# Joining the two low-half subtractions of an expert layer, and signalling less often

## The diff under test

The two subtractions of `lo1` become one over both halves, at the place of the second half's; so do those of `lo2`. ScalarE signals a layer once, after its second half. The exponentials of the router, the router's weights and the one-hot rows also signal once for several operations; one-hot rows after the first ring are covered by the count of additions. VectorE's own steps that nobody waits for do not signal. No computation is changed.

```diff
             def exps(g):
...
                 for i in range(GS[g]):
-                    nc.scalar.activation(ew[:, i, :], lg[:, i, :], ACT.Exp, bias=nmx[:, i:i + 1],
-                                         accum_out=es[:, i:i + 1]).then_inc(s["ex_ready"], 1)
+                    ins = nc.scalar.activation(ew[:, i, :], lg[:, i, :], ACT.Exp, bias=nmx[:, i:i + 1],
+                                               accum_out=es[:, i:i + 1])
+                ins.then_inc(s["ex_ready"], 1)
 
...
                 nc.scalar.activation(h1[:, e % 2, 0, h, 0:w], PA[:, h, 0:w], ACT.Relu, bias=sh, scale=sc)
-                nc.scalar.activation(PA[:, h, 0:w], PA[:, h, 0:w], ACT.Relu, bias=sh,
-                                     scale=sc).then_inc(s["z1_ready"], 1)
+                ins = nc.scalar.activation(PA[:, h, 0:w], PA[:, h, 0:w], ACT.Relu, bias=sh, scale=sc)
+                if h == 1:
+                    ins.then_inc(s["z1_ready"], 1)
 
...
                 nc.scalar.activation(h2[:, e % 2, 0, h, 0:w], PB[:, h, 0:w], ACT.Relu, bias=sh, scale=sc)
-                nc.scalar.activation(PB[:, h, 0:w], PB[:, h, 0:w], ACT.Relu, bias=sh,
-                                     scale=sc).then_inc(s["z2_ready"], 1)
+                ins = nc.scalar.activation(PB[:, h, 0:w], PB[:, h, 0:w], ACT.Relu, bias=sh, scale=sc)
+                if h == 1:
+                    ins.then_inc(s["z2_ready"], 1)
 
...
                     ins = V.tensor_scalar(onehot[:, k % SLOTS, :], iota_row[:], srel[:, k:k + 1], None, ALU.is_equal)
-                ins.then_inc(s["oh_ready"], 1)
+                return ins
 
...
                     for p in range(2 * blk - 6, min(2 * blk - 4, RING)):
-                        onehots(p)
+                        onehots(p).then_inc(s["oh_ready"], 1)
             dve.wait_ge(s["sched_pe"], 6 + NBLK)
...
             def own(ins, wait=True):
-                ins.then_inc(s["own"], 1)
-                count[0] = count[0] + 1
                 if wait:
+                    ins.then_inc(s["own"], 1)
+                    count[0] = count[0] + 1
                     dve.wait_ge(s["own"], count[0])
...
             def router(g):
                 T = GS[g]
-                dve.wait_ge(s["ex_ready"], FIRST[g + 1])
+                dve.wait_ge(s["ex_ready"], g + 1)
                 own(V.reciprocal(er[:, 0:T], es[:, 0:T]))
...
                 own_at[g] = count[0]
-                V.tensor_tensor(w3[:, 0:T, EX:2 * EX], wn[:, 0:T, :], wh[:, 0:T, :], ALU.subtract).then_inc(s["w_ready"], 1)
+                V.tensor_tensor(w3[:, 0:T, EX:2 * EX], wn[:, 0:T, :], wh[:, 0:T, :], ALU.subtract)
                 for i in (0, 2):
-                    V.tensor_copy(w3[:, 0:T, i * EX:(i + 1) * EX], wh[:, 0:T, :]).then_inc(s["w_ready"], 1)
+                    ins = V.tensor_copy(w3[:, 0:T, i * EX:(i + 1) * EX], wh[:, 0:T, :])
+                ins.then_inc(s["w_ready"], 1)
 
...
 
-            def lo1(x, h):
+            def lo1(x):
                 e, w = x % EX, GS[x // EX] * P
-                dve.wait_ge(s["z1_ready"], 2 * x + h + 1)
-                V.tensor_tensor(h1[:, e % 2, 1, h, 0:w], PA[:, h, 0:w], h1[:, e % 2, 0, h, 0:w],
+                dve.wait_ge(s["z1_ready"], x + 1)
+                V.tensor_tensor(h1[:, e % 2, 1, :, 0:w], PA[:, :, 0:w], h1[:, e % 2, 0, :, 0:w],
                                 ALU.subtract).then_inc(s["lo1_ready"], 1)
 
-            def lo2(x, h):
+            def lo2(x):
                 e, w = x % EX, GS[x // EX] * P
-                dve.wait_ge(s["z2_ready"], 2 * x + h + 1)
-                V.tensor_tensor(h2[:, e % 2, 1, h, 0:w], PB[:, h, 0:w], h2[:, e % 2, 0, h, 0:w],
+                dve.wait_ge(s["z2_ready"], x + 1)
+                V.tensor_tensor(h2[:, e % 2, 1, :, 0:w], PB[:, :, 0:w], h2[:, e % 2, 0, :, 0:w],
                                 ALU.subtract).then_inc(s["lo2_ready"], 1)
...
             maxima(0)
-            for h in range(2):
-                lo1(0, h)
+            lo1(0)
 
...
                     add_pair(p)
-                if x + 1 < EX * G:
-                    lo1(x + 1, 0)
                 if after and e == 6:
...
                 if x + 1 < EX * G:
-                    lo1(x + 1, 1)
+                    lo1(x + 1)
                 if after and e == 5:
...
                     add_pair(p)
-                lo2(x, 0)
                 if two and e == DUE - 1:
...
                     router(g)
-                lo2(x, 1)
+                lo2(x)
                 if e == 0:
...
                     pe.wait_ge(s["select"], NBLK + 2)
-                pe.wait_ge(s["oh_ready"], p + 1)
+                if p < RING:
+                    pe.wait_ge(s["oh_ready"], p + 1)
+                else:
+                    pe.wait_ge(s["acc_done"], 2 * max(p - RING, 4) + 2)
                 evicted(("E", p))
...
             def weights_T(g):
-                pe.wait_ge(s["w_ready"], g * 3 + 3)
+                pe.wait_ge(s["w_ready"], g + 1)
                 for i in range(GS[g]):
...
                 if x >= 1:
-                    pe.wait_ge(s["lo1_ready"], 2 * x + (h - 1))
+                    pe.wait_ge(s["lo1_ready"], x)
                 n = 0
...
                 if h == 0:
-                    pe.wait_ge(s["z1_ready"], 2 * x + 2)
-                    pe.wait_ge(s["lo1_ready"], 2 * x + 2)
+                    pe.wait_ge(s["z1_ready"], x + 1)
+                    pe.wait_ge(s["lo1_ready"], x + 1)
                 if x >= 1:
-                    pe.wait_ge(s["lo2_ready"], 2 * x + (h - 1))
+                    pe.wait_ge(s["lo2_ready"], x)
                 n = 0
...
                     return
-                pe.wait_ge(s["z2_ready"], 2 * x + 2)
-                pe.wait_ge(s["lo2_ready"], 2 * x + 2)
+                pe.wait_ge(s["z2_ready"], x + 1)
+                pe.wait_ge(s["lo2_ready"], x + 1)
                 evicted(("L", x, half))
...
```

## What the kernel has to compute

```python
agg = jax.ops.segment_sum(x[edge_col], edge_row, num_segments=N_NODES)   # 100000 edges
h = agg + (1.0 + EPS) * x
out = (h @ W1 + b1) @ W2 + b2                                            # x = x + out
...
w = jax.nn.softmax(feat @ Wr + br, axis=-1)                              # 8 experts
h = jax.nn.relu(_bn(jnp.einsum('bfd,edh->bfeh', x, W1) + b1, g1, be1, m1, v1))
h = jax.nn.relu(_bn(jnp.einsum('bfeh,ehk->bfek', h, W2) + b2, g2, be2, m2, v2))
y = jnp.einsum('bfeh,ehd->bfed', h, Wo) + bo
return jnp.einsum('bfed,fe->bfd', y, w)                                  # x = x + this
```

## Where the time went without the edit

| | |
|---|---|
| median of three runs | 1382.89 us (1382.33 to 1383.77) |
| the profiled execution | 1382.07 us, span 1380.2 us |
| TensorE (PE) busy | 1215.1 us (88%) |
| VectorE (DVE) busy | 1189.5 us (86%), 3472 instructions |
| ScalarE (ACT) busy | 881.2 us (64%) |
| GpSimd (POOL) busy | 807.9 us (59%), 864 instructions |

### Its profile

One profiled execution on the slowest core, in us unless ns is written; L12 is line 12 of the kernel. 1 busy time (PEld: TensorE's weight loads), 2 busy tenths in 40 slices (PEclk: granted clock), 3 DMA queues, 4 the chain that ended last, 5 costly groups with the idle time before them and its releaser, 6 DMA issues.

```text
span 1380.2 us, 25939 instructions
## 1 busy us (share of the span) xinstructions
PE 1215.1 (88%) x8191; PEld 819.5 (59%) x8191; DVE 1189.5 (86%) x3472; ACT 881.2 (64%) x1627; POOL 807.9 (59%) x864
## 2 busy tenths in 40 slices
PE   2967888767788787999999999999999999999997
PEld 2855665355566555556656666665566667676665
DVE  9999998876889788898898989899898899898865
ACT  7888644465566545666566665756557676767685
POOL 2100001777777777777777777777777777777100
PEclk9977999998999999999999999999999999999999
DMA  9500113634343343433434344343433434343100
GB/s 285 174 1 31 62 52 99 218 106 121 105 125 105 115 121 106 132 103 114 128 107 135 108 120 122 106 136 104 127 116 106 132 104 131 104 129 109 48 12 13
DMA packets 82235, 150.86 MB, mean 109 GB/s; under 512 B 16855, under 2 KB 55034, under 8 KB 82100
## 3 DMA queue, kind: packets, MB, share of 16 engines
q0 software_dynamic: 39840, 108.84, 27.4%
q1 hardware_dynamic: 42260, 40.36, 9.1%
HBM read 129.87 MB, written 19.27 MB: 108 GB/s over the span
## 4 chain that ended last, share of the span: by engine, by line
PE 39%; POOL 23%; DVE 16%; issue 10%; DMA 8%; ACT 3%; DVEq 1%; ACTq 0%; POOLq 0%
POOL gbuf L541 23%; PE PB L1564 10%; PE PA L1548 9%; DMA gbuf<-xn_hilo,dsti 8%; DVE zz L832 5%; DVE zz L833 4%; PE PL L1582 4%; PE PN L1582 3%; PE PT L1582 3%; DVE acc L1066 1%; PE PN L1497 1%; PE PT L1497 1%; PE PL L1497 1%; PE PT L1498 1%; PE PN L1498 1%
## 5 line engine op out<-in xcount | busy, mean ns | idle before, releaser
L541 POOL DMA_INDIRECT gbuf<-xn_hilo,dsti x830 | 793.5, 956 | 450.2 <-issue 228.8
L1548 PE MATMUL PA<-yT,wsplit 128*128 128x512 f16 (+3 forms) x1440 | 294.9, 343 | 1.2 <-DVE h L1162 1.2
L1564 PE MATMUL PB<-h,wsplit 128*128 128x512 f16 (+3 forms) x1440 | 292.5, 341 | 0.0
L738 ACT ACTIVATE h<-PB,bnt,bns 128x512 f16<-128x512 f32 (+3 forms) x240 | 167.7, 699 | 185.1 <-PE PB L1564 182.0
L727 ACT ACTIVATE h<-PA,bnt,bns 128x512 f16<-128x512 f32 (+3 forms) x240 | 167.3, 697 | 182.7 <-PE PA L1548 182.3
L1548 PEld LDWEIGHTS PA<-yT,wsplit 128*128 128x128 f16 x1440 | 137.5, 99 | 89.3 <-issue 3.0
L1564 PEld LDWEIGHTS PB<-h,wsplit 128*128 128x128 f16 x1440 | 137.5, 98 | 86.6 <-issue 1.5
L997 DVE TENSOR_SCALAR onehot<-iota_row,srel 128x128 f16<-128x128 f16 x830 | 181.5, 274 | 0.0
L1168 DVE TENSOR_TENSOR h<-PB,h 128x512 f16<-128x512 f32 (+3 forms) x240 | 140.5, 588 | 46.9 <-ACT PB L739 45.8
L739 ACT ACTIVATE PB<-PB,bnt,bns 128x512 f32<-128x512 f32 (+3 forms) x240 | 159.6, 665 | 0.0
L728 ACT ACTIVATE PA<-PA,bnt,bns 128x512 f32<-128x512 f32 (+3 forms) x240 | 159.4, 664 | 0.0
(11 more groups left out here) (246 smaller groups left out, 1847.1 us busy)
## 6 DMA issues: line engine op xcount, KB each, us to landing
gbuf<-xn_hilo,dsti POOLq DMA_INDIRECT x830, 2.8
xt<-x_whole_bins SPq DMA_DIRECT2D x49, 128.0 KB, 2.7
out<-xt SPq DMA_DIRECT2D x49, 128.0 KB, 2.6
acc<-in_x SPq DMA_DIRECT2D x4, 1536.0 KB
x_whole_bins<-acc SPq DMA_DIRECT2D x4, 1536.0 KB, 12.0
xn_hilo<-xt SPq DMA_DIRECT2D x24, 256.0 KB, 2.1
h<-in_L_ffn_W SPq DMA_DIRECT2D x14, 256.0 KB, 4.2
h<-in_L_ffn_Wo SPq DMA_DIRECT2D x8, 256.0 KB, 4.4
```

What stands on the lines that cost most here:

```text
L541: pool.indirect_dma_start(gbuf[:, k % SLOTS, :], None, xn_dram, bass.IndirectOffsetOnAxis(dsti[:, k:k + 1], 0)).then_inc(gat[k % SLOTS], 16)
L738: nc.scalar.activation(h2[:, e % 2, 0, h, 0:w], PB[:, h, 0:w], ACT.Relu, bias=sh, scale=sc)
L1548: last = T_.matmul(PA[:, h, 0:w], wsp[0][:, e, k, wp, h * P:(h + 1) * P], yT[:, g % 2, yp, k, 0:w], start=n == 0, stop=n == 5)
L1564: last = T_.matmul(PB[:, h, 0:w], wsp[1][:, e, k, wp, h * P:(h + 1) * P], h1[:, e % 2, yp, k, 0:w], start=n == 0, stop=n == 5)
```

## A guess before measuring

GpSimd's gathers and, toward the end, TensorE were taken to bind. Most of VectorE's 40 us turns idle; 1 to 3 us gained with gathers, 0 to 1 plus 0.4 us lost late: sum -1 us, 1382.0 us, range 1378.0 to 1386.5.

## Timing with the edit

The edit hardly moved the run time (+0.44%).

The changed kernel takes 1389.09 us (median of eight runs, 1387.85 to 1389.40) against 1382.31 us before, measured beside it. The ratio is 1.0044, with an interval of 1.0033 to 1.0055: slower by 0.44%, or some 6 to 7 us. Two further executions of the changed kernel are on record, the profiled one with 1388.63 us and one with 1385.74 us. The profiled execution has a span of 1386.5 us against 1380.2 us.

The account below looks back on a forecast made before the run.

Parts of the forecast that it names:

- The saving: VectorE's low-half subtractions: 240 of 480 go, at 0.17 us fixed each, some 40 us over 120 expert steps.
- The waits: Joined subtraction on VectorE: it waits for ScalarE's second half (halves already wait 46 and 17 us), finishing about 0.4 us later.
- the other side: Late joined operation misses TensorE's start: 0.4 us in a tenth of 120 steps and each last eleven; 1389 us; slower 0.15.
- The sign in the gather stretch: In the stretch with gathers, freed VectorE time may spare TensorE 1 to 3 us of waits for emptied banks.
- gathers set the pace early and TensorE late: From 300 us, GpSimd starts a gather every 1.25 us, unshortened; toward the end TensorE binds, busy 194.6 of 200 us.
- The last group: Layer 3's first matrix products find the joined result just in time: 0 to 1 us for eleven steps, 0.4 for the last.
- fewer signals are worth nothing: Signals saved throughout the kernel: worth nothing by themselves, because the waits stay, on other counts.

## Review

### Why the prediction was wrong

Forecast were 1382.0 us, with 1378.0 to 1386.5 as the range; measured were 1389.09 us against 1382.31 us, slower by 0.44%.

**The main cause.** Joining the two low-half subtractions of a layer made VectorE late in the steps in which ScalarE and TensorE wait for it. With the join alone the kernel took 1388.5 us, with the saved signals alone 1383.2 us (ratio 1.0002 to before). TensorE lost nothing up to expert step 76 of 120 (it was 0.9 us ahead) and 7.2 us from there to the end. Of these, 2.0, 1.2, 0.7, 0.7 and 0.8 us, together 5.4 us, went in the steps of experts 4 to 7 in five of the last six groups of eight steps. There VectorE has the row additions and statistics of the next group besides its usual work, its `xt` and pair additions free the PSUM banks later, and TensorE idles up to an operation of VectorE and goes on 0.09 to 0.15 us after it.

**The saving was counted too large.** The prediction took 240 operations at 0.17 us fixed, some 40 us. By the sum of their durations, 36 us were saved (282.0 us for 480 halves, 245.9 us for 240 joined ones: 0.15 us each). The Trainium skill, in "VectorE: DVE Perf Modes", The TRN2 errata, gives 120 cycles fixed for an operation from PSUM at 0.96 GHz, by estimate 0.125 us; the 0.15 us measured here are a little more. But an operation of VectorE that waits for nothing starts before its forerunner ends, so that durations overlap. Of two halves back to back the timeline before has this (start, us, what):

```profile
1213.57 1.02 DVE L1162 TENSOR_TENSOR h<-PA,h 128x384 f16<-128x384 f32 x2
```

Two halves of 0.56 us take 1.02 us, and the joined one takes 0.96 us. The Trainium skill says so too, in "VectorE: DVE Perf Modes", The DRAIN you can't avoid: a next operation that is not held starts earlier; this trace agrees, with 1.02 against twice 0.56 us. In all VectorE's busy time fell by 16.2 us (1189.5 to 1173.3), less than half of what was counted, or 0.07 us for each of the 240 operations that went.

**The waits were counted too small.** "About 0.4 us later" was right for a single joined operation (0.96 against 0.56 us with three bins, 1.22 against 0.69 us with four), and was applied only to the operation that needs its result. What it did to VectorE's own queue was named only in the sentence on the other side. The first half had lain in time in which VectorE would have waited anyway: for ScalarE's second half (62.5 us of such waits before, 85.0 after), and between two pair additions (19.1 us before, 32.8 after). The second is no net loss, for the additions' waits for matrix products fell by 13.0 us at the same time. In all VectorE's idle time grew by 22.5 us while 16.2 us of work were saved, and the difference is the 6.3 us by which the profile got longer.

**The sign in the gather stretch was wrong.** "The freed time may spare TensorE 1 to 3 us of waits for emptied banks" is the step that failed. It took VectorE's share of busy time (179 to 182 of 200 us) as the thing that sets when a bank is free, and the share did fall, to 176. But a bank becomes free at a place in VectorE's program, and those places came later. In expert step 85 the additions to `xt` that free a bank started at 1118.45 in place of 1116.28 us, 2.17 us later, while TensorE had come to this step only 1.03 us later; it stood idle for 0.69 us in front of that bank and went on 0.1 us after they ended. Over the whole stretch with pair additions, to step 108, the kernel lost 4.3 us where 1 to 3 us were to be gained; 2.0 us more came after that, where 0.4 to 1.4 us had been counted.

**That gathers set the pace early and TensorE late was right,** and the runs bear it out better than the prediction used it. Joined for the first 72 steps and apart after them, the kernel took 1381.8 us (ratio 0.9996, 0.9986 to 1.0006). A late VectorE is free of charge while the gathers bind, and is paid for after that.

**The last group was right in kind and a little small.** The matrix products of layer 3 were to find the joined result just in time, at a cost of 0 to 1 us, and the last one 0.4 us late. In the place that the prediction counted from, layer 3's weight load starts 0.07 us after the joined result is there and nothing waits. From step 111 to 118 the changed kernel loses 0.5 us, 0.3 of it at the router's weights and not at layer 3; 0.8 us more were lost just before, between layer 2 of step 108 and layer 2 of step 109. At the end TensorE waits for the whole layer 2 of a step with nothing to hide it, twice and not once; before:

```profile
1368.46 1.47 PE L1582 MATMUL PT<-wsplit,h 128*128 128x256 f16 x12 [1.43 <-ACT PB L739]
...
1373.97 1.47 PE L1582 MATMUL PL<-wsplit,h 128*128 128x256 f16 x12 [1.43 <-ACT PB L739]
```

and after, 0.40 us more each time:

```profile
1374.43 1.47 PE L1585 MATMUL PT<-wsplit,h 128*128 128x256 f16 x12 [1.83 <-issue]
...
1380.34 1.47 PE L1585 MATMUL PL<-wsplit,h 128*128 128x256 f16 x12 [1.83 <-issue]
```

**The strongest way to the other side** gave 1389 us, by 0.4 us in each of the last eleven steps and in a tenth of the 120. The time came out so by luck. These terms add up to 9.2 us, which would be some 1392 us. And the route was another: the last eleven steps cost 1.2 us from layer 2 of the first of them to the end, and the rest came in few places at 0.7 to 2.0 us each, where VectorE's delay reaches a bank that TensorE needs and, by way of the statistics, ScalarE.

**That fewer signals are worth nothing was right:** 1.0002, 0.9990 to 1.0014. The Trainium skill, in "VectorE: DVE Perf Modes", The DRAIN you can't avoid, states the same of eight copies, with a signal after each or after the last alone; this case's runs agree.

**What stays open.** With the halves apart only in the steps of experts 4, 5 and 6 the ratio was 1.0030, not near 1. With as many steps apart at experts 7, 0 and 1 it was 1.0042 (the intervals overlap). The traces show that the place matters from step 84 to 87, where the first loses next to nothing and the second 1.15 us. From step 92 to 111 they lose 2.6 and 2.7 us, nearly the 2.9 us of the changed kernel, so there the joins left elsewhere in the group were enough. How much of that comes from VectorE entering the step of expert 4 late was not measured by itself. Nor was it shown how the loss divides between the waits for ScalarE and the stops of up to 0.8 us between pair additions. The code loads ten bin registers at one pair in five, and that is argued, not shown, to be what the first half used to cover.

### What to carry to other kernels

Before joining two operations of an engine that works through its queue in order, look at what lies around the first of them. If the engine would wait there in any case, the first one was free, and the joined one moves its whole time behind the later input. Count a fused operation's saving from starts to starts, not from durations. And judge it where the other engines wait for this one: here three fifths of the steps could be joined for nothing, and the rest carried the whole loss.

### What the runs showed of the hardware

In three of the eight profiled executions (the signals alone, the join alone, and layer 2's halves apart) TensorE's granted clock fell for some 3 us between 1310 and 1318 us. It was at the lower of its two levels, 1.2 GHz, in part of this stretch: the mean over 10 us is 0.83 in the run of the join alone and 1.00 in the changed kernel's. TensorE had stood idle just before for 2.36 us in the first and 2.37 us in the second, of which only the first had the fall; with the signals alone it was 1.96 us and the clock fell, in the kernel before it was 1.97 us and it didn't. Where the clock fell, the kernel lost 1.7 us between steps 109 and 110. It may be a reason why executions scatter by a microsecond or more, with the signals alone from 1379.8 to 1384.9 us, but only the profiled executions show the clock over time, so this is not shown. Neither the kernel before nor the changed kernel has this fall in its profile, so the 6.3 us between them don't come from it. The join alone, then the changed kernel (length, busy us of the engines, clock, DMA share, GB/s):

```profile
1310.00:1320.00 10.00, 7.64 (x45) 4.80 (x44) 4.81 (x9) 7.84 (x15) 0.00 (x0) 0.83 0.01 2
```

```profile
1310.00:1320.00 10.00, 7.63 (x55) 5.03 (x53) 5.70 (x15) 7.92 (x15) 0.00 (x0) 1.00 0.01 2
```
